# Ramp into the second attention layer: normalisation ahead of row additions, root behind its table load, a quarter of the value rows behind the first queries

**Profiler page.** The page is one execution under the profiler, slowest core; times in us unless marked ns, Lnnn a source line. Parts: engine busy times, 40 slices in busy tenths (PEclk is TensorE's granted clock), DMA queues, the critical chain, the costliest instruction groups (busy, mean ns, idle before and its releaser), DMA issues.

```text
span 2422.1 us, 35892 instructions
## 1 busy us (share of the span) xinstructions
PE 2345.0 (97%) x13616; PEld 1970.5 (81%) x13616; DVE 1218.0 (50%) x2037; ACT 869.4 (36%) x2511; POOL 812.8 (34%) x597
## 2 busy tenths in 40 slices
PE   7989999999999999999988899999999999999999
PEld 5767888888888888878866678888888888888887
DVE  6985333344533334465679843343354333344654
ACT  7954222232422222332379542222233222233321
POOL 6964223233322323120069543231343323132100
PEclk9999999999999999999999999999999999999999
DMA  5002111112111111111320021110111111110110
GB/s 208 10 19 83 36 35 52 44 61 57 36 33 38 35 44 48 62 44 61 120 81 6 19 83 36 44 61 27 61 57 36 35 44 35 35 53 14 61 44 35
DMA packets 37798, 120.54 MB, mean 50 GB/s; under 512 B 3617, under 2 KB 3873, under 8 KB 37665
## 3 DMA queue, kind: packets, MB, share of 16 engines
q1 hardware_dynamic: 37664, 118.69, 14.6%
HBM read 114.48 MB, written 4.19 MB: 49 GB/s over the span
## 4 chain that ended last, share of the span: by engine, by line
PE 86%; POOL 7%; DVE 3%; ACT 2%; issue 2%; DMA 0%; SPq 0%; POOLq 0%; DVEq 0%; ACTq 0%
PE PS L634 72%; PE PS L862 5%; PE PS L878 5%; PE PS L870 2%; POOL XN L471 1%; POOL HF L471 1%; POOL X L505 1%; POOL W L495 1%; POOL XN L464 1%; POOL P0D L471 1%; ACT AT L1237 1%; ACT PS L1237 1%; DVE XN L1524 1%; POOL W L420 1%; POOL P0D L464 0%
## 5 line engine op out<-in xcount | busy, mean ns | idle before, releaser
L634 PE MATMUL PS<-AT,W 128*128 128x512 f32 x2496 | 602.2, 392 | 2.5 <-DVE AT L1534 2.4
L634 PEld LDWEIGHTS PS<-AT,W 128*128 128x128 f32 x2496 | 467.9, 189 | 104.0 <-DVE AT L1534 5.2
L1413 DVE TENSOR_TENSOR X<-PS,X 128x512 f32<-128x512 f32 x416 | 286.6, 690 | 365.2 <-PE PS L634 354.4
L534 POOL TENSOR_TENSOR PR<-PR,RC 128x512 f32<-128x512 f32 x128 | 133.3, 1041 | 960.9 <-DVE RC L1621 960.9
L634 PE MATMUL PS<-W,CX 128*128 128x512 f32 x1632 | 403.7, 399 | 8.4 <-DVE Q L1438 4.8
L634 PE MATMUL PS<-CT,W 128*128 128x512 f32 x1584 | 394.8, 399 | 10.7 <-DVE CT L1408 10.7
L634 PE MATMUL PS<-WV,CT 128*128 128x512 f32 (+1 forms) x1920 | 366.8, 350 | 0.0
L634 PEld LDWEIGHTS PS<-W,CX 128*128 128x128 f32 x1632 | 298.3, 188 | 73.7 <-issue 8.9
L634 PEld LDWEIGHTS PS<-WV,CT 128*128 128x128 f32 x1920 | 308.6, 189 | 45.2 <-issue 0.8
L634 PEld LDWEIGHTS PS<-CT,W 128*128 128x128 f32 x1584 | 290.5, 190 | 65.5 <-issue 10.9
L1264 ACT ACTIVATE CX<-PS,VEC 128x512 fp32r<-128x512 f32 x128 | 88.1, 688 | 649.8 <-PE PS L878 649.8
(11 more groups left out here) (123 smaller groups left out, 2917.9 us busy)
## 6 DMA issues: line engine op xcount, KB each, us to landing
RAW<-in_wq SPq DMA_DIRECT2D x44, 512.0 KB, 4.5
RAW<-in_wo SPq DMA_DIRECT2D x44, 512.0 KB, 3.5
RAW<-in_wk SPq DMA_DIRECT2D x40, 512.0 KB, 3.4
RAW<-in_wv SPq DMA_DIRECT2D x40, 512.0 KB, 3.8
raw_c<-in_cT SPq DMA_DIRECT2D x8, 512.0 KB, 6.0
raw_x<-in_xT SPq DMA_DIRECT2D x8, 512.0 KB, 5.6
BVR<-in_bv_rows SPq DMA_DIRECT2D x8, 512.0 KB, 3.9
X<-in_x SPq DMA_DIRECT2D x4, 1024.0 KB, 10.8
```

The lines of the kernel that those rows point to most:

```text
L534: nc.gpsimd.tensor_tensor(PR[:, :, 0:P], PR[:, :, 0:P], RC[:, 0, 0:BT].unsqueeze(2).to_broadcast([P, BT, P]), ALU.mult).then_inc(norm_done, 1)
L634: ins = nc.tensor.matmul(out, lhs(c, a), rhs(c, b), start=(k == 0), stop=(k == total - 1))
L1413: V_.tensor_tensor(X[:, tile, :], PS[:, bank, :], X[:, tile, :], ALU.add).then_inc(done, 1)
```

**Old kernel.**

| | before |
|---|---|
| median of 3 runs | 2425.54 us (2425.48 to 2425.89) |
| profiled execution, its own time | 2423.91 us |
| span of the profile | 2422.1 us |
| mean granted TensorE clock | 0.993 of full |
| TensorE matmul busy | 2345.0 us (97%) |
| VectorE busy | 1218.0 us (50%) |
| ScalarE busy | 869.4 us (36%) |
| GpSimd busy | 812.8 us (34%) |

**Computes.**

```python
def _gqa_forward(hidden_state, encoder_hidden_state, mask, Wq, bq, Wk, bk, Wv, bv, Wo, bo, gamma, beta):
    ...
    attn = jax.nn.softmax(scores, axis=-1)
    out = jnp.einsum('bkgls,bksd->bkgld', attn, v)
    out = out.transpose(0, 3, 1, 2, 4).reshape(b, l, H)
    out = out @ Wo + bo
    x = out + hidden_state
    mu = jnp.mean(x, axis=-1, keepdims=True)
    var = jnp.var(x, axis=-1, keepdims=True)
    return (x - mu) * jax.lax.rsqrt(var + EPS) * gamma + beta
...
def _cross_attention(q_in, kv_in, wq, bq, wk, bk, wv, bv, wo, bo, bias_k, bias_v):
    ...
    weights = jax.nn.softmax(logits, axis=-1)
    ctx = jnp.einsum('bhqt,bthk->bqhk', weights, vh).reshape(b, q_len, H * K)
    return ctx @ wo + bo
...
h = _layer_norm(x, ln1_scale, ln1_offset)
x = res + _cross_attention(h, xf_1, wq1, bq1, wk1, bk1, wv1, bv1, wo1, bo1, bias_k1, bias_v1)
res = x
h = _layer_norm(x, ln2_scale, ln2_offset)
x = res + _cross_attention(h, xf_2, wq2, bq2, wk2, bk2, wv2, bv2, wo2, bo2, bias_k2, bias_v2)
h = _layer_norm(x, ln_mlp_scale, ln_mlp_offset)
h = jax.nn.gelu(h @ w_fc1 + b_fc1, approximate=False) @ w_fc2 + b_fc2
return x + h
```

**Modification.** VectorE's list: the low part of the last context (`cxlo0`) goes ahead of the statistics of block 0, and its normalisation (`apply(0)`) ahead of the four additions of the last output rows; for block 1 the whole of `own`, the statistics, the root and `apply(1)` go ahead of the second maximum, and the low parts of block 1 ahead of the low part of the first context.

ScalarE's list: the root of block 1 goes right behind its table load, and the high parts of block 1 ahead of the first context's. TensorE's list: the transposes of block 0 are taken singly with waits of their own, in other banks, and the last quarter of the block's values goes behind the first queries; the transposes of block 1 are taken in two parts. GpSimd's list: the subtraction on the first 1024 value-bias elements is cut in 256 and 768, the second behind `own`, and the split of the output slab waits for `apply(0)`. In the turn to the feed-forward block one high part changes places with a copy of turned weights.

```diff
--- before.py
+++ after.py
@@ -164,8 +164,8 @@
 
         BANKS_MLP = (BS, BS + 1, BPT, BPV)
         BANKS_NEXT, BANKS_WARM, BANKS_LAST = (BA, BS, BS + 1, BPT), (BPV, BD, BB, BA), (BA, BB, BS, BS + 1)
-        BANKS_FIRST, BANKS_TURN = (BA, BPV, BS, BB), (BA, BB, BS, BS + 1)
-        LAST_ROWS = (BS, BA, BS + 1, BPT)
+        BANKS_FIRST, BANKS_TURN = (BPV, BB, BS, BS + 1), (BA, BB, BS, BS + 1)
+        LAST_ROWS = (BS, BS + 1, BA, BPT)
 
 
         ld_vec, ld_ident, ld_masks, ld_bo = sem("ld_vec"), sem("ld_ident"), sem("ld_masks"), sem("ld_bo")
@@ -191,7 +191,7 @@
 
         ln_stats, ln_step, sd_done = sem("ln_stats"), sem("ln_step"), sem("sd_done")
         xn_done, tr_ps, f_done, at_hi, at_lo = (sem(n) for n in ("xn_done", "tr_ps", "f_done", "at_hi", "at_lo"))
-        bo_tile, bo_added, vb_done = sem("bo_tile"), sem("bo_added"), sem("vb_done")
+        bo_tile, bo_added, vb_done, low_rows = sem("bo_tile"), sem("bo_added"), sem("vb_done"), sem("low_rows")
 
         q_ps, q_ev, k_ps, k_ev, v_ps, v_ev = (sem(n) for n in ("q_ps", "q_ev", "k_ps", "k_ev", "v_ps", "v_ev"))
         s_ps, max_done, exp_done, rc_done, norm_done = (sem(n) for n in ("s_ps", "max_done", "exp_done", "rc_done", "norm_done"))
@@ -511,6 +511,11 @@
                     nc.gpsimd.tensor_tensor(BVR[:, rows], BVR[:, rows], BIASVR[:, rows] if ly or part else ROWV[:],
                                             ALU.subtract).then_inc(vb_done, 1)
 
+                def first_rows():
+
+                    pool.wait_ge(ld_rows[0], hf * LAYERS * 32 + 32)
+                    nc.gpsimd.tensor_tensor(BVR[:, 0:256], BVR[:, 0:256], ROWV[:, 0:256], ALU.subtract).then_inc(vb_done, 1)
+
                 sub(0)
                 sub(1)
                 norm(0)
@@ -519,7 +524,7 @@
                     if s + 1 < STEPS0:
                         norm(s + 1)
                     if s == STEPS0 - 2:
-                        sub_rows(0, 0)
+                        first_rows()
                     if s + 3 < STEPS0:
                         sub(s + 3)
                     if s in BO_AT:
@@ -528,6 +533,9 @@
                         n, parts = SPLIT_AT[s]
                         pieces(n, parts, s)
 
+                pool.wait_ge(own_done, hf * TB + 1)
+                nc.gpsimd.tensor_tensor(BVR[:, 256:1024], BVR[:, 256:1024], ROWV[:, 256:1024], ALU.subtract).then_inc(low_rows, 1)
+
                 def weights(n, h):
 
                     pool.wait_ge(rc_done, n * 2 + (h + 1))
@@ -548,6 +556,7 @@
                         n = b0 + g * TB
                         if first and ly == 0:
                             pool.wait_ge(o0_ps, (hf + 1) * ROWS0)
+                            pool.wait_ge(xn_done, norm_index(hf, 0) * TB + 1)
                             psplit(3, lq + g)
                             weights(n, 0)
                         else:
@@ -949,14 +958,19 @@
                         unit(g + 1, 1, ahead, old=None, v=VV, col=256, ready=2)
 
                     def first_unit():
+                        norm_t(norm_index(hf, ly), 0, BANKS_FIRST, range(1))
+                        pe.wait_ge(k_ev, b0 * 2 + 2)
+                        norm_t(norm_index(hf, ly), 0, BANKS_FIRST, range(1, 2))
+                        for c in range(2, C):
+                            pe.wait_ge(xadd, x_count(hf, b0) - BT + c - 1)
+                            norm_t(norm_index(hf, ly), 0, BANKS_FIRST, (c,))
+                        pe.wait_ge(v_ev, b0 * 2 + 1)
+                        values(b0 + 1, 1, lv, None, (0, 1))
+                        pe.wait_ge(v_ev, b0 * 2 + 2)
+                        values(b0 + 1, 1, lv, None, (2,))
                         pe.wait_ge(xadd, x_count(hf, b0))
-                        norm_t(norm_index(hf, ly), 0, BANKS_FIRST, range(C - 1))
-                        pe.wait_ge(k_ev, b0 * 2 + 2)
-                        norm_t(norm_index(hf, ly), 0, BANKS_FIRST, range(C - 1, C))
-                        for i in range(2):
-                            pe.wait_ge(v_ev, b0 * 2 + (i + 1))
-                            values(b0 + 1, 1, lv, None, (2 * i, 2 * i + 1))
                         queries(b0, 0, 0, lq, at_now)
+                        values(b0 + 1, 1, lv, None, (3,))
                         scores(b0, 0)
                         queries(b0, 0, 1, lq)
                         keys(b0 + 1, 1, 0, lk)
@@ -964,8 +978,9 @@
                         scores(b0, 1)
                         weigh(b0, 0, 0)
                         pe.wait_ge(k_ev, b0 * 2 + 3)
+                        norm_t(norm_index(hf, ly), 1, BANKS_TURN, range(2))
                         pe.wait_ge(exp_done, b0 * 2 + 2)
-                        norm_t(norm_index(hf, ly), 1, BANKS_TURN)
+                        norm_t(norm_index(hf, ly), 1, BANKS_TURN, range(2, C))
                         transposes(b0, 1)
                         queries(b0 + 1, 1, 0, lq, at_now + 4)
                         weigh(b0, 0, 1)
@@ -1284,13 +1299,13 @@
                         exps(b0, 0)
                         qev(b0, 1, 1)
                         warm(ACT.Sqrt)
+                        root(hf * 8 + 3)
                         first_keys(0, BB, 1)
                         turned(b0, 0)
-                        root(hf * 8 + 3)
                         warm(ACT.Exp)
                         exps(b0, 1)
+                        norm_high(ly, 1, BANKS_TURN)
                         cx_high(b0, 0, 0, 0)
-                        norm_high(ly, 1, BANKS_TURN)
                         turned(b0, 1)
                         qev(b0 + 1, 0, 0)
                         cx_high(b0, 0, 1, 0)
@@ -1334,9 +1349,9 @@
                         cx_high(n, g, 0, 1)
                         exps(n, 1)
                         warm(ACT.Gelu)
-                        norm_high(LAYERS, 0, BANKS_LAST, range(2))
+                        norm_high(LAYERS, 0, BANKS_LAST, range(1))
                         turned(n, 1)
-                        norm_high(LAYERS, 0, BANKS_LAST, range(2, 3))
+                        norm_high(LAYERS, 0, BANKS_LAST, range(1, 3))
                         cx_high(n, g, 1, 1)
                         norm_high(LAYERS, 0, BANKS_LAST, range(3, C))
 
@@ -1593,14 +1608,14 @@
 
                 own(0, 1)
                 first_values()
+                cxlo0(UNITS0 - 1)
                 own_stats(0)
                 variances(hf * 8 + 1, 1e-5)
-                cxlo0(UNITS0 - 1)
                 roots(hf * 8 + 1)
+                dve.wait_ge(t0_ps, s0 + STEPS0 - 2)
+                apply(0)
                 for t in range(BT):
                     add0(3, t, LAST_ROWS[t])
-                dve.wait_ge(t0_ps, s0 + STEPS0 - 2)
-                apply(0)
                 stats(1, range(BT), x0 + ROWS0 - BT + 1)
                 variances(hf * 8 + 2, 1e-6)
                 lows(i1, 0, BANKS_FIRST, range(1))
@@ -1690,20 +1705,19 @@
                         unit(g + 1, 1, ahead)
 
                     def first_unit():
-                        own(1, 1, range(2))
+                        own(1, 1)
                         top(b0, 0)
-                        own(1, 1, range(2, BT))
+                        own_stats(1)
                         inverse(b0, 0)
-                        own_stats(1)
                         variances(rounds + 1, 1e-5)
-                        top(b0, 1)
                         roots(rounds + 1)
                         dve.wait_ge(tr_ps, (i1 * TB + 1) * C)
                         apply(1)
+                        top(b0, 1)
                         inverse(b0, 1)
                         vev(b0 + 1, 1, 0)
+                        lows(i1, 1, BANKS_TURN)
                         cx_low(b0, 0, 0, 0)
-                        lows(i1, 1, BANKS_TURN)
                         cx_low(b0, 0, 1, 0)
 
                     def next_unit():
@@ -1767,6 +1781,7 @@
 
                     if ly == 0:
                         first_unit()
+                        dve.wait_ge(low_rows, hf + 1)
                     else:
                         next_unit()
                     unit(0, 1, lambda: wide_vev(1, 0))
```

**After the run.** The edit saved 0.62% of the run time.

| | before | after |
|---|---|---|
| median | 2425.51 us (2424.55 to 2425.89, 4 runs) | 2410.26 us (2409.97 to 2410.81, 4 runs) |
| profiled execution, its own time | 2423.91 us | 2410.44 us |
| span of the profile | 2422.1 us | 2408.3 us |
| mean granted TensorE clock | 0.993 | 0.999 |

The changed kernel takes 0.9938 of the time before, 95% interval 0.9925 to 0.9952. It is faster by 15.25 us in the medians and by 13.8 us in the two spans; the other 1.5 us lie in executions that left no trace.

What follows compares the result with a forecast made beforehand. The prediction took TensorE in the ramps to be waiting on VectorE's list. It gave 4.9 us to each ramp, 9.8 us for both, and nothing to the turn, for 2415.7 us, range 2411.5 to 2420.0.

Steps and rivals of the forecast that it cites:

- The direction: Whole kernel: faster with chance 0.88, the same 0.09, slower 0.03.
- the gain of each ramp: Ramp up to the second unit's scores: 4.9 us for each ramp, 9.8 us for both.
- the turn to the feed-forward block: Turn after the ramp: ends on the same last low part, so it was given nothing.
- the earlier low part: Last context's low part on VectorE: starts near 166.7 instead of 169.74 us, so the last rows begin about 3 us sooner.
- TensorE waits on VectorE's list in the ramp: Ramp: TensorE is not the limit; it stands 3.23 us for the low part VectorE starts after the statistics.
- moving the split: GpSimd's slab split beside block 0's normalisation: moved behind it; 4.33 us there against 1.91 us on block 1.
- the normalisation ends near 173.5 us: Block 0's normalisation on VectorE: end near 173.5 instead of 180.1 us.
- the queries near 185.5 us: First queries in the ramp: should end near 185.5 instead of 190.7 us.
- block 1's normalisation: Block 1 on VectorE: end brought from 202.9 to about 196.5 us by the earlier root and normalisation.
- the high parts behind it: High parts behind block 1's normalisation: start only about 5 us sooner, as the second exponentials now follow the normalisation.
- the second unit's scores: End of the first ramp: scores at about 206.9 instead of 211.75 us.
- The second ramp: Second pass of the ramp: given the same 4.9 us as the first.

**Why the prediction was right in direction and too small.**

The prediction said 2415.7 us, 9.8 us less, in a range from 2411.5 to 2420.0 us; measured were 2410.26 us. The direction was right, and the measured time lies 1.2 us below the range. Three steps failed: the gain of each ramp was put too low (4.9 us against 6.2 and 6.5), above all behind the first queries; the turn to the feed-forward block was put at nothing and gave 0.8 us each time; and the earlier low part, priced as a gain, cost the ramp 1.0 to 1.2 us. A ramp is here the stretch from TensorE's last product of weights and values in the first layer to the scores of the second unit; it took 46.67 and 46.99 us before and 40.44 and 40.45 us after.

**The main cause.** The largest single part of the gain is GpSimd's split of a weight slab, which no longer runs beside VectorE's normalisation of block 0. Before, that normalisation took 4.33 us with the split beside it; after, it takes 1.91 us, and the difference of 2.42 us is the length of the split's subtraction. One wait added to the kernel before, which holds the split behind the normalisation, took it from 2424.74 us (its median on that chip) to 2419.18 us and each ramp from 46.7 and 47.0 us to 42.6 and 42.5 us; taking that wait out of the changed kernel made each ramp 2.7 us longer (40.4 to 43.1 us). So the split is worth 2.4 to 2.7 us of the 6.2 to 6.5 us per ramp. The Trainium skill, "SBUF — State Buffer", section "Who interferes with whom", says that a VectorE instruction with two inputs in SBUF contends with a GpSimd instruction that reads SBUF, and, of VectorE's 2-port modes, which `tensor_scalar` can enter, that whoever issues first gets the shared pair of ports for the whole instruction and the other blocks fully. The traces agree that one of them stands until the other is done: the normalisation, a `tensor_scalar`, lost the 2.42 us, and with the wait taken out a step of two inputs that otherwise takes 0.16 us took 2.23 us and ended with GpSimd's subtraction.

**The second cause: the half clock behind TensorE's waits.** Before, TensorE waited 3.23 us ahead of the last 12 matmuls of the first layer, which then took 4.61 us at a granted clock of 0.64; in the kernel with the one added wait the same rows behind a wait of 3.17 us took 3.02 us at 1.00. The 1.6 us between them and the 2.42 us of the split make up 4.0 of the 4.06 us by which that kernel's first ramp is shorter. The change took that wait away, and its ramps run at a clock of 1.00. That the kernel with the one added wait kept the full clock there was luck, as its wait was nearly the same. Over whole executions the mean granted clock was 0.991 to 0.993 in 22 of the kernel before and 0.996 to 0.999 in the four of the changed one.

**The rest of the ramp.** From the kernel with the one added wait to the changed one are another 2.1 us per ramp. With block 1's old order put back alone the ramps were 1.0 us longer. With the normalisation put back behind the row additions they were 0.6 us longer, and the trace shows GpSimd's split there again: it ran later and held the variance step ahead of block 1's root for 0.80 us instead of 0.17 us.

The low part of the last context ahead of the statistics costs time: with it alone put back behind them, the ramps were 1.0 to 1.2 us shorter (39.2 and 39.4 us), since VectorE stands 1.44 us for its input. It stands there because the change had also brought VectorE forward. GpSimd's subtraction on the value-bias elements, cut from 1024 to 256, holds a four-element step of VectorE for 0.65 us, where the uncut one held it for 2.29 us; the prediction has no term for this. In the kernel before VectorE was busy until 166.72 us and the low part's input was there at 166.48 us, so it would not have stood for it; that order was not tried there. The quarter of the values behind the first queries and the cut of GpSimd's subtraction were not tried alone, so how the remainder divides among them is open.

Point by point:

- That TensorE waits on VectorE's list in the ramp, and that moving the split brings the normalisation from 4.33 us to that of block 1, 1.91 us: right. That the normalisation ends near 173.5 us and the queries near 185.5 us: right, they ended at 173.83 and 185.52 us.
- That the low part started earlier is a gain, since TensorE stood 3.23 us for it: the earlier start came about, but the gain did not. With the low part alone put back in the changed kernel, TensorE waited 1.45 us again and the ramp was not longer but shorter; what the old wait of 3.23 us did cost is the lower clock behind it.
- The sum of the ramp, 4.9 us, was mis-sized, and this step failed; it was 6.2 and 6.5 us. About 1 us is the stretch behind the first queries: block 1's normalisation was put at 196.5 us and ended at 195.80 us, the high parts behind it came 5.9 us sooner instead of 5, and the second unit's scores came at 205.90 instead of 206.9 us. Another 0.4 us is that the ramp of the changed kernel began that much later, so that its length fell by that much more than its end. The second ramp was taken as a copy of the first; its transposes had run at a clock of 0.55 before (3.45 against 1.94 us), and it lost 0.3 us more.
- The turn to the feed-forward block was given nothing, since it ends on the same last low part. This step failed: each turn, from the last scores to the second hidden block, became 0.8 us shorter (19.1 to 18.3 us). Before, the last high part waited behind a context product that TensorE made at the lower clock after 2.32 us of waiting (1.89 us); after, the wait was 1.0 us and the product took 1.16 us. With the exchange undone alone, the turn in which the clock held was 0.1 us longer and the one in which it fell 1.0 us.
- The ramps hold 12.8 of the 13.8 us between the two traces and the turns 1.7 us; the other stretches became some 0.6 us longer. The medians are 15.25 us apart, and no trace shows the other 1.5 us.

**What to carry to other kernels.**

When one instruction takes longer than its twin elsewhere (4.33 against 1.91 us here), look at what GpSimd does in the same microseconds: a wait that holds GpSimd's work back by a few microseconds gave more (2.4 to 2.7 us per ramp) than any single reordering of VectorE's list that was tried (1.2 us at most), and no wait for the held slab showed in the ramps. Where a split is only moved, look at what it meets at its new place: started some 2.4 us later it met a step of VectorE again and cost 0.6 us. A wait of TensorE is worth removing only if it sets the end or if the clock falls behind it, so price both: the wait by what the next chain waits for, the clock by the same matmuls at full clock. Work out a ramp that occurs twice both times, as its two passes can differ in the granted clock.

**What the runs showed of the hardware.**

- A VectorE step on 128x4 elements, 0.16 us elsewhere, took 2.23 us while GpSimd's subtraction on 128x1024 elements ran; another one took 2.29 us beside a subtraction on 1024 elements and 0.65 us beside one on 256. The additions, which read one operand from PSUM, were not touched: four took 2.48 us with the split's subtraction beside the last 1.1 us of them in the changed kernel, and 2.48 us without it in the kernel that normalises behind them.
- The same wait of TensorE can be followed by either clock. Waits of 3.23 and 3.17 us were followed by 12 matmuls of 4.61 and 3.02 us, and two waits of 2.32 us in one execution by products of 1.16 and 2.08 us.
- The first layer differed by up to 2 us between kernels that share its code (its last product started between 164.87 and 166.93 us). In the three kernels in which it started latest, the first 12 matmuls of the program took 5.46 us, in the others 4.5 to 5.0 us. So the ramps' own lengths, not the whole time, separated edits worth 1 us.
